# Twenty-six unread matrix products at the head of the Fourier stage

## The edit

TensorE gets 26 instructions ahead of its first wait in the Fourier stage. Each multiplies the identity matrix, read as half-width numbers (128 x 256, of which the first 128 columns are the weights), by all of its 256 columns, into the first 256 columns of bank 5. Nobody reads them there.

```diff
+def keep_busy(nc, to, ident, n):
+
+    half = ident[:, :].bitcast(F16)
+    for _ in range(n):
+        nc.tensor.matmul(to[:, 0:2 * P], half[:, 0:P], half[:, :], start=True, stop=True)
...
         @block.tensor
         def _(pe):
+            keep_busy(nc, bank[5], ident, 26)
             pe.wait_ge(loaded, 16 * len(tables))
             pe.wait_ge(inputs.rows_in, 16 * DTILES)
```

## The computation

```python
def _L2_conv_ref(x, w1, w2, lin1_w, lin1_b, lin2_w, lin2_b):
    xf = jnp.fft.rfft2(x)
    w1c = w1[..., 0] + 1j * w1[..., 1]
    w2c = w2[..., 0] + 1j * w2[..., 1]
    out_ft = jnp.zeros((B, O, H, W // 2 + 1), jnp.complex64)
    out_ft = out_ft.at[:, :, :m1, :m2].set(jnp.einsum('bixy,ioxy->boxy', xf[:, :, :m1, :m2], w1c))
    out_ft = out_ft.at[:, :, H - m1:, :m2].set(jnp.einsum('bixy,ioxy->boxy', xf[:, :, H - m1:, :m2], w2c))
    x_fno = jnp.fft.irfft2(out_ft, s=(H, W))
    cr, ci = _cft2d(x, m1 // 4, m2 // 4, L_SEG, M_CHEB)
    flat = jnp.stack([cr, ci], axis=-1).reshape(B, -1)
    h = jax.nn.gelu(flat @ lin1_w + lin1_b, approximate=False)
    corr = h @ lin2_w + lin2_b
    return x_fno + corr[:, :, None, None]
...
x = x + _L2_conv_ref(_gn(x), ...)
```

## Where the time went without the edit

| | |
|---|---|
| median of 3 runs | 502.07 us (501.5 to 503.37) |
| profiled execution, its own time | 499.72 us |
| span of its slowest core (core 7) | 497.8 us |
| spans of the eight cores | 487.9 to 497.8 us |
| mean granted TensorE clock, by core | 0.920 to 0.930 |
| PE busy on core 7 | 416.5 us (84%) |
| VectorE, ScalarE, GpSimd busy | 351.1, 286.3, 206.9 us |
| Fourier stage on core 7, last load of its rows issued to the next stage's first instruction | 389.42 to 429.47 us |

### Its profile

One profiled execution on the slowest core, in us unless ns is written; L12 is line 12 of the kernel. 1 busy time (PEld: TensorE's weight loads), 2 busy tenths in 40 slices (PEclk: granted clock), 3 DMA queues, 4 the chain that ended last, 5 costly groups with the idle time before them and its releaser, 6 DMA issues. The chain is left out here.

```text
span 497.8 us, 14228 instructions; the slowest of 8 cores (487.9 to 497.8 us)
## 1 busy us (share of the span) xinstructions
PE 416.5 (84%) x5567; PEld 284.5 (57%) x5567; DVE 351.1 (71%) x766; ACT 286.3 (58%) x894; POOL 206.9 (42%) x175
## 2 busy tenths in 40 slices
PE   0584898999999999984996989989995498788997
PEld 0263676776677767751431444655553497357885
DVE  2644997999999999975234566879896151873885
ACT  1273997998999989962461757759552112242322
POOL 0005986898988989742026243443200000042000
PEclk9996998999999999997998799979999557897999
DMA  5095882031334311004238935586612300060000
GB/s 134 0 215 153 211 228 67 19 93 49 104 115 147 89 39 28 23 4 132 58 111 179 210 121 90 138 150 115 137 39 53 93 4 3 0 168 1 2 17 32
DMA packets 39415, 44.46 MB, mean 89 GB/s; under 512 B 11632, under 2 KB 34169, under 8 KB 38969
## 3 DMA queue, kind: packets, MB, share of 16 engines
q1 hardware_dynamic: 35788, 36.39, 30.1%
q0 software_dynamic: 2304, 6.43, 4.8%
q10 hardware_dynamic: 1248, 0.64, 0.5%
HBM read 28.87 MB, written 12.51 MB: 83 GB/s over the span
## 5 line engine op out<-in xcount | busy, mean ns | idle before, releaser
L444 ACT ACTIVATE at_probs<-at_sc,at_nmx 128x196 f32<-128x196 f32 x288 | 121.2, 434 | 21.6 <-DVE at_nmx L326 21.1
L295 POOL TENSOR_TENSOR at_probs<-at_probs,at_rs 128x784 f32<-128x784 f32 x72 | 113.7, 1579 | 24.1 <-DVE at_rs L331 24.1
L523 PE MATMUL at_pt<-ident,at_probs 128*98 128x128 f32 x576 | 78.5, 280 | 7.3 <-DVE at_pts L336 4.3
L523 PEld LDWEIGHTS at_pt<-ident,at_probs 128*98 128x98 f32 x576 | 61.3, 130 | 29.1 <-issue 25.7
L1020 ACT ACTIVATE dn_mix<-dn_mps 128x432 f32<-128x432 f32 x96 | 46.4, 534 | 45.9 <-PE dn_mps L879 45.5
L326 DVE TENSOR_REDUCE at_nmx<-at_sc 128x4 f32<-128x784 f32 x72 | 69.3, 963 | 4.2 <-PE at_sc L511 4.0
L510 PE MATMUL at_sc<-at_k_pairs,at_qw 128*128 128x196 f16 x288 | 58.1, 259 | 8.9 <-DVE at_qw L224 6.9
L444 ACT ACTIVATION_READ_ACCUMULATOR at_probs<-at_sc,at_nmx 128x1 f32 x288 | 61.3, 213 | 0.0
L224 POOL TENSOR_TENSOR at_qw<-at_q_pairs,at_hm_wide 128x512 f16<-128x512 f16 x36 | 41.7, 1162 | 41.6 <-DMA at_q_pairs<-attention_queries 40.3
L511 PE MATMUL at_sc<-at_rel_pairs,at_qw 128*128 128x196 f16 x288 | 57.6, 254 | 0.0
L1118 DVE TENSOR_SCALAR dn_mix<-dn_mps 128x432 f32<-128x432 f32 x96 | 53.4, 597 | 3.9 <-PE dn_mps L879 3.8
(11 more groups left out here) (210 smaller groups left out, 628.3 us busy)
## 6 DMA issues: line engine op xcount, KB each, us to landing
fw_memory<-in_spectral SPq DMA_DIRECT2D x8, 512.0 KB, 3.7
at_vs<-attention_values SPq DMA_DIRECT2D x72, 49.0 KB
deform_corners<-dn_split POOLq DMA_DIRECT2D x10, 243.0 KB, 3.0
at_q_pairs<-attention_queries SPq DMA_DIRECT2D x12, 192.0 KB, 6.4
dn_patch<-deform_pixels SPq DMA_DIRECT2D x6, 384.0 KB
dn_offs<-deform_maps POOLq DMA_DIRECT2D x4, 486.0 KB, 6.4
dn_stack<-deform_corners SPq DMA_DIRECT2D x8, 216.0 KB
attention_values<-at_vrow SPq DMA_DIRECT2D x6, 256.0 KB, 8.8
```

What stands on the lines that cost most here:

```text
L295: nc.gpsimd.tensor_tensor(probs[s][p][:, :, :, :], probs[s][p][:, :, :, :], rs[s][:, 2 * p:2 * p + 2, :].unsqueeze(3).broadcast_to([P, 2, ...
L444: nc.scalar.activation(probs[s][p][:, b, j, :], sc[p][:, b, NK * j:NK * j + NK], ACT.Exp, bias=nmx[s][:, 2 * p + b, j:j + 1], accum_out=su ...
L523: mm = nc.tensor.transpose(pt[b % 2][0:HK, o:o + P], probs[s][p][:, b % 2, j, HK * c:HK * c + HK], ident)
```

## Forecast, written ahead of the run

TensorE at its lower clock was taken to bound the head of the Fourier stage. Savings of 4.4 and 5 us, 9.4 less 1.2 for dummies on the path, gave 8.2 us: 494.0 us predicted, between 490.5 and 500.5.

## Measured

The kernel now needs 1.4% less time.

| | before | changed |
|---|---|---|
| median, first comparison (6 runs each) | 502.61 us | 494.16 us |
| ratio, with its 95% interval | | 0.9858 (0.982 to 0.9896) |
| profiled execution, its own time | 499.72 us | 493.33 us |
| span of its slowest core | 497.8 us (core 7) | 491.4 us (core 6) |
| spans of the eight cores | 487.9 to 497.8 us | 482.1 to 491.4 us |

A ratio here compares only the fast runs of the two kernels, those within 1.5% of their kernel's shortest time and with neither half of the chip held back at a lower clock, while a median takes in every run, so that a ratio can differ from the quotient of its medians.

What follows compares the result with a forecast made beforehand.

Steps and rivals of the forecast that it cites:

- What is hidden and what is on the path: Head of the Fourier stage: 3.8 us of the dummies hidden behind the rows' load, up to 1.7 on the path, about 1.2.
- The row transform: First products of the Fourier stage: at full clock instead of half they save 4.4 us.
- Once up, I expect the clock to hold: Fourier stage after the dummies: clock stays at 1.00, as it did with PE busy for 8.40 of 10.50 us.
- the term of 5 us for the weight products and the mixing: Later steps of the Fourier stage: weight products and mixing save 5 us at full clock.
- The sign taken for it: Last part of the old stage: clock at 1.00 with PE busy for 8.40 of 10.50 us, taken to show it holds.
- The sum: Whole Fourier stage: 9.4 us saved less 1.2 on the path is 8.2 us.
- the second term: Weight products and mixing in the Fourier stage: 5 us saved at full clock.
- the cost: Head of the Fourier stage: dummies on the path take up to 1.7 us, about 1.2 if the clock rises early.
- The other side: One slowest core's clock stays low, dummies delay the first product by 1.7 us: 503.8 us; chance of slower 0.11.

## Afterwards

### Why the prediction was right in the whole and wrong in one step

The main cause of the measured outcome is TensorE's clock in the row transform. The prediction said that the idle wait for the rows leaves the clock at half and that dense dummies in that wait raise it. On all eight cores of the changed kernel the clock was 1.00 when the row transform ran, and this took 6.40 us in place of 11.57. With the dummies (the 26 unread products) cut to 8 columns each it took 11.57 us at a clock of 0.50, and the kernel was no faster (500.1 against 500.76 us). With 13 dummies one core got the higher clock and seven did not, and their row transforms took 6.5 us and 11.6.

- **What is hidden and what is on the path: right.** The prediction put 3.8 us of the dummies behind the wait for the rows and about 1.2 on the path. The real products began 4.63 us after the entry to the stage in place of 3.74, and 4.99 when the change was run again: 0.9 and 1.3 us. With all 26 behind the wait the first real product began at 8.49 us, so the place ahead of the wait is worth 3.5 to 3.9 us.
- **The row transform: right, and mis-sized downwards.** The prediction counted 4.4 us for it; the rows gave 5.2 and the column transform behind them 0.7, 5.8 together (11.57 + 2.10 less 6.40 + 1.44).
- **"Once up, I expect the clock to hold": wrong, and with it the term of 5 us for the weight products and the mixing.** The sign taken for it was the last part of the old stage on core 7, 10.50 us with PE busy for 8.40 at a clock of 1.00. It was the wrong sign even then: on cores 1, 4, 5 and 6 of the same trace the clock was up in that part, fell to 0.50 and rose again before the stage ended. The fall on core 4 of the kernel before, with the stretch ahead of it:

```profile
407.60:414.00 6.40, 4.66 (x221) 4.19 (x212) 1.73 (x4) 1.43 (x3) 0.00 (x0) 1.00 0.02 5
414.40:417.40 3.00, 2.87 (x5) 1.51 (x6) 0.62 (x1) 0.51 (x3) 0.00 (x0) 0.50 0.00 0
```

  In the changed kernel's slowest core the clock fell between 402.6 and 403.1 us, in the hidden layer's products of one column each. The windows just ahead of and behind the fall:

```profile
399.90:402.60 2.70, 2.21 (x151) 2.17 (x151) 2.14 (x8) 0.00 (x0) 0.00 (x0) 1.00 0.03 7
402.90:404.40 1.50, 1.50 (x8) 1.50 (x8) 1.43 (x5) 0.00 (x0) 0.00 (x0) 0.50 0.00 0
```

  The hidden layer's weight products gave 1.2 us and the mixing 0.3, 1.5 in place of 5. With 12 more dummies ahead of the hidden layer and 8 ahead of the mixing the clock stayed at 1.00 and the mixing took 3.52 us in place of 5.55, but these dummies cost 1.6 us of the 2.0 that they gave, and with a first wait that happened to be 0.5 us longer the stage was no shorter: 34.25 us. The term would have been too large even at full clock. Those two steps then took 6.19 us together, about 1.0 of them for the 8 dummies, against 9.35 before the change, so they had some 4.1 us to give.
- **The sum.** 8.2 us were forecast. The stage gave 6.4 (5.8 + 1.5 - 0.9) and, when run again, 6.1. The medians lay 8.5 and 7.2 us apart. That the forecast of 494.0 met the measured 494.16 so closely is partly luck: the error of 3.5 us in the second term was made up by 1.4 in the first, by 0.3 in the cost, and by the scatter of the slowest core.
- **The other side.** The prediction feared that the clock would fail to rise on a slow core. It rose on all eight, twice; with half the dummies it failed on seven. The fear was sound, and 26 are no more than just enough: when the change was run again, the clock of core 5 was still 0.50 until 395.0 us and 1.00 from 395.3, when its real products had already begun (394.9), so that core paid for all 26 at half clock.

The Trainium skill ("TensorE: Matmul & The Clock Gate", section "What's actually happening") describes two levels, 1.2 GHz for an idle and 2.4 GHz for a busy engine. The two levels are those of the traces, 0.50 and 1.00. The same page of the Trainium skill, in "Why this matters for your kernels", advises against idle gaps between bursts of products to avoid a drop. Here the drop came with PE busy for 2.21 of the 2.70 us ahead of it, and before the change the clock stayed at 0.50 with PE busy for 22.35 of 22.90 us; on both points the measurement decides.

### What to carry to other kernels

Where TensorE waits for data at the head of a stage and its granted clock reads 0.50 through the work behind the wait, unread products in the wait can buy the higher clock cheaply: 0.9 to 1.3 us on the path bought 7.3 us of shorter steps. Make the stretch long enough for every core, since 13 products did it on one core of eight and 26 on all. Don't count on the clock afterwards from a busy share; look at each step in the trace, and set what a second batch costs against what the step has to give.

### What the runs showed of the hardware

- A PE that the profile shows as 98% busy (22.35 of 22.90 us) can stand at half clock the whole time. On all eight cores of the kernel before, the clock rose only while the mixing ran, 3.3 to 5.9 us after its first product.
- The clock's rise does not come at the same point on every core: with the same 26 dummies it rose 2.7 to 5.9 us after the entry to the stage, and the first real product began 4.1 to 5.5 us after it.
- The clock differs from core to core in the last stage too, which this change does not touch. It took 62.2 to 68.3 us over the cores of both kernels' first traces, and 71.2 us on one core of the kernel with the dummies behind the wait, where the first batches of 24 products took 4.49 and 5.23 us before they settled at 2.73:

```profile
450.22 4.49 PE fc_qps L2025 x24
...
458.52 5.23 PE fc_qps L2025 x24
...
466.43 2.73 PE fc_qps L2025 x24
```

  This scatter is as large as the gain, and the metric takes the slowest of eight. A stage's own length, over all cores, says more on such a change than one median.
